# Start of a gated cross-attention and mixture-of-experts kernel: a key mask transposed on TensorE, reordered loads and key-table reads

## The chip, the cores and the metric

The kernel runs on one core of one Trainium2 chip. The metric is the device time of one execution in microseconds. Three runs of the kernel before gave 542.15, 542.91 and 543.58; the median is 542.91.

## What is computed

```
h   = layernorm(x)                                   # x: 2 x 1024 x 256
q, k, v = h @ Wq.T + bq, ctx @ Wk.T + bk, ctx @ Wv.T + bv     # ctx: 2 x 154 x 256, 16 heads of 16
s   = where(mask == 0, -1e9, q k^T / 4)              # mask: 1024 x 154, the same for all heads
x   = x + tanh(g_xattn) * (softmax(s) v @ Wo.T + bo)
probs = softmax(layernorm(x) @ Wg)                   # 8 experts, the best 2 of each token
y   = gelu(row @ W1[e] + b1[e]) @ W2[e] + b2[e]      # at most 538 rows of each expert
x   = x + tanh(g_ffn) * (gated sum of the two y)
```

## The kernel before, in words

**Order of the work.** The 2048 tokens are four chunks c of 512 (QC), each four tiles of 128 (QT). Attention goes over the four chunks; in each, a step j of eight handles one pair of heads. After that the eight experts follow. The order of every engine is written out by hand, one program for each engine, tied by semaphores.

**Tables.** To keep float32 accuracy with bfloat16 products, keys and queries are split into a high and a low part. The key projection (L1133 to L1138 on TensorE, L584 on ScalarE, L872 on VectorE) gives `khl`, which SyncE writes to DRAM (L340) and reads back in another layout into `ks` (six DMAs, L343 to L348, rows of 154 keys, 308 bytes). The queries of a chunk go the same way: `queries` (L1020), `q_high` (L508), `q_low` (L708), two writes, and three reads into `qs` (`q_bounce`, L350). For chunk 0 ScalarE's queue issues the two writes (L592); SyncE waits for them, and reads.

**Maxima and shift.** TensorE makes scores with queries in rows (`row_products`, L1028: first an identity times the mask `mq`, then queries times keys), VectorE takes the maxima of both heads. For chunk 0 that is `first_score_rows` (L1038) and `first_maxes` (L714), 16 reductions of two tiles. `m_halves` (L732) and `shift_rows` (L1056) turn the maxima into rows of `qs`, ScalarE copies them (`m_rows`, L525), SyncE spreads them over the pairs (`m_spread`, L363). For chunk c + 1 the same is done in steps 3 to 7 of chunk c.

**Scores.** `scores` (L1063) makes scores with keys in rows: identity times `mt`, then keys times queries, in three parts of 103 rows. `exps` (L543) is on ScalarE, `lows` (L745) on VectorE, `values` (L1076) on TensorE. `mt` is the mask with keys in rows; VectorE makes it at L881 from `mti`, a transposed integer mask of 1344 KB that GpSimd's queue loads (L422). `mq` is made at L878 from `mqi`.

**Values of the context.** `own_values(b)` (L1125 on TensorE, L843 on VectorE) projects values of batch b; it comes after the first maxima for b = 0, and at step 2 of chunk 0 for b = 1.

**Layer norm.** `norm_x(c)` (L702) uses GpSimd for the inverse root (`rsqrt`, L425) and writes `xn`, which TensorE transposes (`transposes("xt", c, ...)`, L1007) at step 0 of the chunk before, and `queries` uses at step 1. `add_bias` (L429) on GpSimd adds the output bias times the gate to x.

**Queues.** SyncE loads x of chunk 0, the identity, Wq, the mask and `shift_sel`, and after the first q_bounce chunk 2 of x, Wo and chunk 3. GpSimd loads four small constants, chunk 1 of x, the transposed mask, then `b2`. ScalarE loads the context, Wk, `small`, three more constants, the rest of the context and Wv. VectorE waits for three side constants (L864) before it makes `idb`, the bfloat16 identity (L866). Two of PSUM's banks are shared in a fixed turn (`misc_turns`, L52): a user waits until the one two before it is released.

```
            pe.wait_ge(s_ctx, 48)            # L1133: keys first, then the transposes of x
            ...
            pe.wait_ge(s_qin, 48)            # L1145: query table
            pe.wait_ge(s_kin, 16 * 8)        # key table and shift_sel
            first_score_rows()
            shift_rows(0)
            pe.wait_ge(s_wv, 48)
            own_values(0)
            pe.wait_ge(s_setup, 3)           # L1151: mt
```

Of the kernel before, what the change touches and what calls it, by code (L numbers as in the profile page):

```python
# [17 lines left out]
KEYS = 154  # L18
# [7 lines left out]
P = 128  # L26
# [22 lines left out]
MROWS = 112  # L49


def misc_turns():  # L52

    order = [("k", 0), ("k", 1), ("xt", 0, 0), ("xt", 0, 1), ("q", 0, 0), ("q", 0, 1)]
    order += [("m", 0)] + [("v", i) for i in range(3)]
# [15 lines left out]
def misc_uses(c, j):  # L71
# [5 lines left out]
    if c == 0 and j == 2:  # L77
        out += [("v", i) for i in range(3, 6)]
    if c >= 1:
        out += post_uses(c - 1, j)  # L80
# [19 lines left out]
def build(nc, a):  # L100
    ctx = ExitStack()
    with ctx:
# [40 lines left out]
        half = small[:, 24:28]  # L143
# [7 lines left out]
        mqi = sb("mqi", [P, 8, KEYS], I32)  # L151
        mti = sb("mti", [P, 3, S], I32)
        mq = sb("mq", [P, 8, KEYS], BF16)
# [50 lines left out]
        s_cpool = sem("s_cpool")  # L204
        s_mask, s_maskt = sem("s_mask"), sem("s_maskt")
        s_setup = sem("s_setup")
# [6 lines left out]
        s_kin = sem("s_kin")  # L213
# [34 lines left out]
        def released(name):  # L248
# [4 lines left out]
                    "m": (s_m0, c + 1), "at": (s_att, KD * c + k + 1), "wo": (s_x2, 2 * c + k + 1),  # L253
# [24 lines left out]
        def side_constants(eng):  # L278

            eng.wait_ge(s_side, 16 * 3)  # L280
# [26 lines left out]
        xg = view("xg", mti, [SLOT, 2, ST5, XW], F32)  # L307
# [16 lines left out]

        @block.sync
        def _(sp):
# [7 lines left out]
            sp.dma_start(mqi[:], a["mask"].rearrange("(t p) k -> p t k", p=P)).then_inc(s_mask, 16)  # L334
            for b in range(B):
                sp.dma_start(ks[96:128, b, :, 0:PK], a["shift_sel"].bitcast(BF16)).then_inc(s_kin, 16)

# [3 lines left out]
            sp.wait_ge(s_kout, 32)  # L341
            sp.wait_ge(s_zero, 1)
            for g in range(3):  # L343
                src = kq[1 if g == 2 else 0]
                for par in range(2):
                    v = src.rearrange("(j r) (b n) -> r b j n", r=2 * DK, b=B)
                    sp.dma_start(ks[g * 32 + par * DK:g * 32 + (par + 1) * DK, :, :, par * KEYS:(par + 1) * KEYS],
                                 v[par * DK:(par + 1) * DK]).then_inc(s_kin, 16)  # L348
# [24 lines left out]
            q_bounce(0)  # L373
            load_x(2)
# [37 lines left out]
        def _(pool):  # L412
            pool.dma_start(b1T[:], a["b1T"]).then_inc(s_cpool, 16)
            pool.dma_start(tokid[:], a["tokid"]).then_inc(s_cpool, 16)
# [14 lines left out]
            def add_bias(c):  # L429

                pool.wait_ge(s_xn, QT * (c + 1))
                if c == 0:
                    pool.wait_ge(s_setup, 1)
# [890 lines left out]
```

## Time and profile before

| what | value |
|---|---|
| median of 3 runs | 542.91 us |
| profiled execution, its own time | 544.45 us |
| its span in the trace | 542.6 us |
| PE, DVE, ACT, POOL busy | 77%, 63%, 29%, 28% of the span |
| mean granted TensorE clock | 0.871 of full |
| DMA | 52.21 MB, mean 96 GB/s; share 0.8 to 1.0 in the first 20 us |

PE is TensorE, DVE VectorE, ACT ScalarE, POOL GpSimd, SP SyncE; SPq, ACTq and POOLq are their instructions that issue DMAs. Times are from the start of the span. "Idle before" is what the engine waited for. The granted clock of 1.00 stands for 2.4 GHz, 0.50 for 1.2 GHz. The chain of waits is followed back from the last instruction, at each step to what released it.

### The profile page before, as it was taken

What the parts mean: (1) busy time and instruction counts of PE and PEld (TensorE: products, weight loads), DVE (VectorE), ACT (ScalarE), POOL (GpSimd) and SP (SyncE); (2) the same over time, 40 slices, a digit from 0 to 9 for tenths busy, and PEclk for the clock granted to TensorE, in tenths of its full rate; (3) what the DMA queues carried; (4) which work ended last, traced back from release to release, by engine and by line L of the source; (5) the groups of instructions that cost most, each with busy time, mean ns of one, the idle gap of its engine ahead of it and who ended that gap; (6) DMA issues with size and microseconds to landing.
All of it is one profiled execution on the core that took longest, in us unless ns stands there. A gap on an engine that the chain in (4) does not pass through costs nothing.

```text
span 542.6 us, 8670 instructions
## 1 busy us (share of the span) xinstructions
PE 416.1 (77%) x3336; PEld 323.8 (60%) x3336; DVE 339.7 (63%) x810; ACT 156.1 (29%) x337; POOL 152.5 (28%) x124
## 2 busy tenths in 40 slices
PE   3318979797956796976640199999999999999890
PEld 1104645464634564665530179898989898979790
DVE  3538789877686787866446048485848484848420
ACT  1100523542334333544110151414141415050500
POOL 6240001301117200520504103334434343434342
PEclk9858889898877997788565589999999999999996
DMA  8990146225722500220211311818282718161221
GB/s 233 231 244 15 30 126 221 77 74 147 239 64 72 138 1 1 68 69 1 80 39 49 112 42 15 211 24 216 32 211 28 215 22 218 19 178 21 26 26 17
DMA packets 46227, 52.21 MB, mean 96 GB/s; under 512 B 11304, under 2 KB 42494, under 8 KB 45848
## 3 DMA queue, kind: packets, MB, share of 16 engines
q1 hardware_dynamic: 26288, 28.69, 18.7%
q0 software_dynamic: 14528, 16.77, 14.7%
q10 hardware_dynamic: 5376, 6.27, 3.8%
q8 instruction: 23, 0.38, 0.3%
q14 instruction: 12, 0.10, 0.1%
HBM read 37.57 MB, written 18.20 MB: 103 GB/s over the span
## 4 chain that ended last, share of the span: by engine, by line
PE 56%; DVE 14%; POOL 8%; DMA 8%; issue 7%; ACT 2%; SPq 1%; ACTq 1%; POOLq 1%; DVEq 0%
PE ps L1222 9%; PE ps L1223 8%; PE ps L1242 7%; PE ps L1244 7%; PE ps L1243 6%; POOL expert_rows L453 6%; PE ps L1033 4%; DVE pl L686 4%; PE ps L1017 4%; PE ps L1035 3%; DMA qs<-q_high 2%; DMA k_low<-khl 2%; PE ps L1072 2%; PE ps L1011 2%; PE ps L1073 2%
## 5 line engine op out<-in xcount | busy, mean ns | idle before, releaser
L1244 PE MATMUL ps<-w,p 128*108 128x256 bf16 (+1 forms) x320 | 88.1, 275 | 0.0
L646 ACT ACTIVATE x<-ps,b1c 128x270 f32<-128x270 f32 x112 | 48.3, 482 | 128.7 <-PE ps L1222 128.7
L1242 PE MATMUL ps<-w,x 128*108 128x256 bf16 (+1 forms) x280 | 77.3, 276 | 1.8 <-DVE p L686 1.7
L1243 PE MATMUL ps<-qs,x 128*108 128x256 bf16 (+1 forms) x280 | 75.7, 270 | 0.0
L686 DVE TENSOR_TENSOR p<-x 128x538 bf16<-128x538 f32 x56 | 40.3, 720 | 48.1 <-ACT x L646 48.1
L1222 PE MATMUL ps<-ks,w 128*128 128x270 bf16 x256 | 67.9, 284 | 1.9 <-DVE ks L686 1.9
L1223 PE MATMUL ps<-ks,w 128*128 128x268 bf16 x256 | 67.0, 284 | 0.0
L1033 PE MATMUL ps<-mq,idb 128*128 128x308 bf16 x128 | 42.7, 338 | 29.1 <-DMA qs<-q_high 27.9
L686 DVE TENSOR_TENSOR pl<-p 103x1536 bf16<-103x1536 f32 x32 | 56.8, 1777 | 10.7 <-ACT p L549 10.7
L500 POOL DMA_INDIRECT out_y<-ou,idt x20 | 40.4, 2018 | 80.9 <-DVE ou L972 62.1
L453 POOL DMA_INDIRECT expert_rows<-xs,dsti x32 | 33.9, 1060 | 95.4 <-DVE xs L830 87.0
L500 POOL DMA_INDIRECT out_y<-xs,idt x20 | 40.1, 2005 | 71.5 <-DVE xs L972 63.7
L549 ACT ACTIVATE p<-ps 103x512 f32<-103x512 f32 x96 | 51.9, 600 | 12.1 <-PE ps L1073 10.9
L728 DVE TENSOR_REDUCE nm<-ps 128x2 f32<-128x308 f32 x96 | 42.0, 474 | 15.1 <-PE ps L1035 10.8
L686 DVE TENSOR_TENSOR qs<-w 128x256 bf16<-128x256 f32 x128 | 45.1, 415 | 0.0
L1033 PEld LDWEIGHTS ps<-mq,idb 128*128 128x128 bf16 x128 | 13.5, 106 | 50.7 <-issue 20.2
L1072 PE MATMUL ps<-mt,idb 103*103 103x512 bf16 x96 | 42.7, 444 | 0.0
L1073 PE MATMUL ps<-qs,ks 128*103 128x512 bf16 x96 | 42.1, 438 | 0.0
L1035 PE MATMUL ps<-ks,qs 96*128 96x308 bf16 x128 | 41.6, 330 | 0.0
L1244 PEld LDWEIGHTS ps<-w,p 128*108 128x108 bf16 (+1 forms) x320 | 40.3, 126 | 0.0
L1088 PE MATMUL ps<-vs,p 103*128 103x66 bf16 x384 | 37.1, 206 | 3.4 <-ACT ou L558 1.7
L1242 PEld LDWEIGHTS ps<-w,x 128*108 128x108 bf16 (+1 forms) x280 | 35.8, 128 | 3.5 <-DVE p L686 3.0
(138 smaller groups left out, 769.3 us busy)
## 6 DMA issues: line engine op xcount, KB each, us to landing
w<-in_W SPq DMA_DIRECT2D x12, 1024.0 KB, 7.1
expert_rows<-in_empty POOLq DMA_DIRECT2D x8, 546.4 KB, 4.8
w<-in_W ACTq DMA_DIRECT2D x4, 1024.0 KB, 7.6
mti<-expert_rows SPq DMA_DIRECT2D x8, 438.8 KB
qs<-q_high SPq DMA_DIRECT2D x8, 256.0 KB, 5.0
out_y<-x SPq DMA_DIRECT2D x4, 512.0 KB, 4.2
x<-in_x SPq DMA_DIRECT2D x3, 512.0 KB, 8.5
mti<-in_maskT POOLq DMA_DIRECT2D x1, 1344.0 KB, 16.7
```

What stands on the lines that cost most here:

```text
L453: pool.indirect_dma_start(out=rows, out_offset=bass.IndirectOffsetOnAxis(ap=dsti[:, k, t:t + 1].bitcast(U32), axis=0), in_=xs[:, c % 2, i, ...
L500: pool.indirect_dma_start(out=a["out"], out_offset=bass.IndirectOffsetOnAxis(ap=idt[0:n, e % 2, t:t + 1].bitcast(U32), axis=0), in_=yb[e % ...
L686: return dve.tensor_tensor(eng_out, full_, hi(full_), ALU.subtract)
L1033: pe.matmul(o.rearrange("p (h k) -> p h k", h=2), idb[:], mq[:, qt:qt + 1, :].to_broadcast([P, 2, KEYS]), start=True, stop=False)
L1035: return pe.matmul(o, qs[0:96, c % 2, j, i * P:(i + 1) * P], ks[0:96, b, j, 0:2 * KEYS], start=False, stop=True)
L1072: pe.matmul(o, idb[0:ROWS, 0:ROWS], mt[:, t, q0:q0 + QC], start=True, stop=False)
L1073: pe.matmul(o, ks[:, b, j, t * ROWS:(t + 1) * ROWS], qs[:, c % 2, j, :], start=False, stop=True).then_inc(sc_full[t], 1)
L1222: ma = pe.matmul(ps[:, H_BANK[b0], 0:CA], l, r[:, 0:CA], start=(n == 0), stop=(n == 5))
L1223: mb = pe.matmul(ps[:, H_BANK[b1], 0:CB], l, r[:, CA:CAP], start=(n == 0), stop=(n == 5))
L1242: pe.matmul(o, hh, wh, start=(m == 0), stop=False)
L1243: pe.matmul(o, hh, wl, start=False, stop=False)
L1244: mm = pe.matmul(o, hlo, wh, start=False, stop=(m == HM - 1))
```

## The change

- Before the loop, TensorE transposes `mq` in pieces of 103 columns (12 transposes for the first half of the tokens, `mask_columns(0)`), and ScalarE copies them to `mt`; the other half follows at step 4 of chunk 0. The transposed mask, its DMA and its VectorE conversion are gone. `mq` now holds 309 columns (the keys twice, and one more), made by two instructions.
- TensorE starts with the transposes of x, then keys, queries, `own_values(0)`, `mask_columns(0)`, and then the first score rows. VectorE takes `own_values(0)` ahead of `first_maxes`; `norm_x(1)` and the side constants follow `m_halves`.
- Chunk 1 of x and `shift_sel` are issued by SyncE after `q_bounce(0)`; chunks 2, 3 and Wo wait until the query table has landed, and so does `b2` on GpSimd's queue (which now also waits for rsqrt(1)).
- The six reads of the key table are shared: three on SyncE's queue, three on GpSimd's.
- `half` is a tile set by GpSimd, no longer a part of the loaded `small`; two of GpSimd's memsets follow rsqrt(0), the one of `vs` is gone. GpSimd's small loads, and two of ScalarE's, are issued after rsqrt(0). The transposed-mask buffer, whose space the experts' rows used, is replaced by a smaller one that the integer mask shares.

```diff
@@ -46,13 +46,12 @@
-MROWS = 112
...
-    order = [("k", 0), ("k", 1), ("xt", 0, 0), ("xt", 0, 1), ("q", 0, 0), ("q", 0, 1)]
-    order += [("m", 0)] + [("v", i) for i in range(3)]
+    order = [("xt", 0, 0), ("xt", 0, 1), ("k", 0), ("k", 1), ("q", 0, 0), ("q", 0, 1)]
+    order += [("v", i) for i in range(3)] + [("mt", 0, t) for t in range(3)] + [("m", 0)]
@@ -76,6 +75,8 @@
+    if c == 0 and j == 4:
+        out += [("mt", 1, t) for t in range(3)]
@@ -148,9 +148,10 @@
-        mqi = sb("mqi", [P, 8, KEYS], I32)
-        mti = sb("mti", [P, 3, S], I32)
-        mq = sb("mq", [P, 8, KEYS], BF16)
+        xgbuf = sb("xgbuf", [P, 2 * ST5 * XW], F32)
+        mqi = xgbuf[:, 0:8 * KEYS].bitcast(I32).rearrange("p (t k) -> p t k", t=8)
+        mq = sb("mq", [P, 8, PK + 1], BF16)
+        half = sb("half", [P, QT], F32)
@@ -277,7 +278,7 @@
-            eng.wait_ge(s_side, 16 * 3)
+            eng.wait_ge(s_side, 16 * 2)
@@ -322,6 +323,15 @@
+        def read_keys(q, par):
...
+            q.wait_ge(s_kout, 32)
+            q.wait_ge(s_zero, 2)
+            for g in range(3):
+                v = kq[1 if g == 2 else 0].rearrange("(j r) (b n) -> r b j n", r=2 * DK, b=B)
+                q.dma_start(ks[g * 32 + par * DK:g * 32 + (par + 1) * DK, :, :, par * KEYS:(par + 1) * KEYS],
+                            v[par * DK:(par + 1) * DK]).then_inc(s_kin[par], 16)
@@ -331,21 +341,11 @@
-            sp.dma_start(mqi[:], a["mask"].rearrange("(t p) k -> p t k", p=P)).then_inc(s_mask, 16)
-            for b in range(B):
-                sp.dma_start(ks[96:128, b, :, 0:PK], a["shift_sel"].bitcast(BF16)).then_inc(s_kin, 16)
...
+            sp.dma_start(mqi, a["mask"].rearrange("(t p) k -> p t k", p=P)).then_inc(s_mask, 16)
...
-            sp.wait_ge(s_kout, 32)
-            sp.wait_ge(s_zero, 1)
-            for g in range(3):
-                src = kq[1 if g == 2 else 0]
-                for par in range(2):
-                    v = src.rearrange("(j r) (b n) -> r b j n", r=2 * DK, b=B)
-                    sp.dma_start(ks[g * 32 + par * DK:g * 32 + (par + 1) * DK, :, :, par * KEYS:(par + 1) * KEYS],
-                                 v[par * DK:(par + 1) * DK]).then_inc(s_kin, 16)
+            read_keys(sp, 0)
@@ -371,6 +371,10 @@
+            load_x(1)
+            for b in range(B):
+                sp.dma_start(ks[96:128, b, :, 0:PK], a["shift_sel"].bitcast(BF16)).then_inc(s_sel, 16)
+            sp.wait_ge(s_qin, 48)
@@ -410,27 +414,18 @@
-            pool.dma_start(b1T[:], a["b1T"]).then_inc(s_cpool, 16)
-            pool.dma_start(tokid[:], a["tokid"]).then_inc(s_cpool, 16)
-            pool.dma_start(dumpf[:], a["dump"]).then_inc(s_cpool, 16)
-            pool.dma_start(wgf[:], a["Wg"].rearrange("(k p) e -> p k e", p=P)).then_inc(s_cpool, 16)
+            pool.memset(half[:], -0.5).then_inc(s_zero, 1)
...
-            pool.memset(mp[:].rearrange("p a b -> p (a b)").bitcast(U32), 0).then_inc(s_zero, 1)
-            pool.memset(vs[:].rearrange("p b t j v -> p (b t j v)").bitcast(U32), 0).then_inc(s_zero, 1)
-            pool.memset(carry[:].bitcast(U32), 0).then_inc(s_zero, 1)
-            pool.dma_start(x[:, QT:2 * QT, :], a["x"][QC:2 * QC, :].rearrange("(t p) d -> p t d", p=P)).then_inc(s_x[1], 16)
-            pool.dma_start(mti[0:MROWS], a["maskT"]).then_inc(s_maskt, 16)
-            constants(pool)
...
-                pool.tensor_tensor(out[:], src[:], half, ALU.pow).then_inc(done, 1)
+                pool.tensor_tensor(out[:], src[:], half[:], ALU.pow).then_inc(done, 1)
...
-                    pool.wait_ge(s_setup, 1)
+                    pool.wait_ge(s_bo, 1)
@@ -454,9 +449,20 @@
+            pool.wait_ge(s_zero, 1)
...
+            pool.memset(mp[:].rearrange("p a b -> p (a b)").bitcast(U32), 0).then_inc(s_zero, 1)
+            pool.memset(carry[:].bitcast(U32), 0).then_inc(s_zero, 1)
+            pool.dma_start(boB[:], bcast(a["bo"], P)).then_inc(s_side, 16)
+            pool.dma_start(trif[:], a["before"]).then_inc(s_side, 16)
+            pool.dma_start(b1T[:], a["b1T"]).then_inc(s_cpool, 16)
+            pool.dma_start(tokid[:], a["tokid"]).then_inc(s_cpool, 16)
+            pool.dma_start(dumpf[:], a["dump"]).then_inc(s_cpool, 16)
+            pool.dma_start(wgf[:], a["Wg"].rearrange("(k p) e -> p k e", p=P)).then_inc(s_cpool, 16)
+            read_keys(pool, 1)
...
+            pool.wait_ge(s_qin, 48)
@@ -529,6 +535,12 @@
+            def mask_columns(h):
+                for t in range(3):
+                    wait_full(act, ("mt", h, t))
+                    act.activation(mt[:, t, h * QC:(h + 1) * QC], bank(("mt", h, t)).bitcast(BF16)[0:ROWS, 0:QC],
+                                   ACT.Copy).then_inc(s_mt, 1)
@@ -573,27 +585,28 @@
-            act.dma_start(trif[:], a["before"]).then_inc(s_side, 16)
-            act.dma_start(boB[:], bcast(a["bo"], P)).then_inc(s_side, 16)
-            act.dma_start(bvB[:], bcast(a["bv"], P)).then_inc(s_side, 16)
+            act.dma_start(wv[:], a["WvT"].rearrange("(k p) n -> p k n", p=P)).then_inc(s_wv, 16)
...
-            act.dma_start(wv[:], a["WvT"].rearrange("(k p) n -> p k n", p=P)).then_inc(s_wv, 16)
+            act.dma_start(bvB[:], bcast(a["bv"], P)).then_inc(s_bv, 16)
...
+            turn("xt", xt, s_xt, 0)
...
-            turn("xt", xt, s_xt, 0)
...
+            mask_columns(0)
...
+                    if c == 0 and j == 4:
+                        mask_columns(1)
@@ -734,7 +747,7 @@
-                    dve.wait_ge(s_zero, 2)
+                    dve.wait_ge(s_zero, 3)
@@ -861,13 +874,7 @@
-            side_constants(dve)
-            dve.wait_ge(s_tanh, 1)
-            mark(dve.tensor_copy(idb[:], idf[:]))
-            mark(dve.tensor_copy(trib[:], trif[:]))
-            mark(dve.memset(onesb[:], 1.0))
-            dve.tensor_scalar(boB[:], boB[:], tgx, None, ALU.mult).then_inc(s_setup, 1)
-            settle()
+            dve.tensor_copy(idb[:], idf[:]).then_inc(s_idb, 1)
@@ -875,15 +882,22 @@
-            dve.tensor_scalar(mq[:], mqi[:], 0, -BIG, ALU.is_equal, ALU.mult).then_inc(s_setup, 1)
-            norm_x(1)
-            dve.wait_ge(s_maskt, 16)
-            dve.tensor_scalar(mt[:], mti[0:ROWS], 0, -BIG, ALU.is_equal, ALU.mult).then_inc(s_setup, 1)
+            for o, src in ((mq[:, :, 0:2 * KEYS].rearrange("p t (h k) -> p t h k", h=2),
+                            mqi.unsqueeze(2).to_broadcast([P, 8, 2, KEYS])),
+                           (mq[:, :, 2 * KEYS:PK], mqi[:, :, 0:PK - 2 * KEYS])):
+                dve.tensor_scalar(o, src, 0, -BIG, ALU.is_equal, ALU.mult).then_inc(s_mq, 1)
...
+            dve.wait_ge(s_bv, 16)
+            own_values(0)
...
+            norm_x(1)
+            side_constants(dve)
...
-            dve.wait_ge(s_zero, 3)
-            own_values(0)
+            dve.wait_ge(s_tanh, 1)
+            dve.tensor_scalar(boB[:], boB[:], tgx, None, ALU.mult).then_inc(s_bo, 1)
+            mark(dve.tensor_copy(trib[:], trif[:]))
+            mark(dve.memset(onesb[:], 1.0))
@@ -1030,8 +1044,7 @@
-                pe.matmul(o.rearrange("p (h k) -> p h k", h=2), idb[:],
-                          mq[:, qt:qt + 1, :].to_broadcast([P, 2, KEYS]), start=True, stop=False)
+                pe.matmul(o, idb[:], mq[:, qt, 0:2 * KEYS], start=True, stop=False)
@@ -1059,6 +1072,14 @@
+            def mask_columns(h):
...
+                for t in range(3):
+                    o = begin(("mt", h, t)).bitcast(BF16)
+                    for i in range(QT):
+                        mm = pe.transpose(o[0:ROWS, i * P:(i + 1) * P], mq[:, h * QT + i, t * ROWS:(t + 1) * ROWS], idb[:])
+                    finish(("mt", h, t), mm)
@@ -1130,25 +1151,29 @@
+            constants(pe)
+            pe.wait_ge(s_xn, QT)
+            transposes("xt", 0, lambda i, k: xn[:, i, k * P:(k + 1) * P])
...
-            constants(pe)
-            pe.wait_ge(s_xn, QT)
-            transposes("xt", 0, lambda i, k: xn[:, i, k * P:(k + 1) * P])
...
-            pe.wait_ge(s_setup, 2)
+            pe.wait_ge(s_wv, 48)
+            own_values(0)
+            pe.wait_ge(s_idb, 1)
+            pe.wait_ge(s_mq, 2)
+            mask_columns(0)
...
-            pe.wait_ge(s_kin, 16 * 8)
+            for par in range(2):
+                pe.wait_ge(s_kin[par], 16 * 3)
...
-            pe.wait_ge(s_wv, 48)
-            own_values(0)
-            pe.wait_ge(s_setup, 3)
+            pe.wait_ge(s_mt, 3)
+            pe.wait_ge(s_sel, 16 * B)
@@ -1177,6 +1202,10 @@
+                    if c == 0 and j == 4:
+                        mask_columns(1)
+                    if c == 1 and j == 0:
+                        pe.wait_ge(s_mt, 6)
```

## Rows read from the trace of the kernel before

**Rows 1.** The chain of waits, start to 76 us: start, length in us, what.
```profile
13.67 0.90 DVE khl L874 x2
...
14.99 10.77 DMA k_low<-khl
...
31.20 7.47 DMA qs<-q_high
...
53.21 0.40 PE ps L1060 x4
53.60 4.29 PE ps L1130 x12
...
61.43 3.45 PE ps L1017 x8
...
66.81 2.50 DMA q_low<-qhl
...
70.19 5.02 DMA qs<-q_high
```

**Rows 2.** Timeline, start to 61 us, engines mixed: start, length, engine, line, operation, idle before.
```profile
4.37 1.41 DVE L691 BATCH_NORM_STATS2 st<-x 128x6 f32<-128x256 f32 x4 [4.37 <-DMA x<-in_x]
...
8.69 4.47 PE L1137 MATMUL ps<-ctxT,wk 128*128 128x308 f32 x8 [8.69 <-DMA wk<-in_WkT]
...
9.41 0.20 ACT L583 ACTIVATE small<-small 128x2 f32<-128x2 f32 x1 [0.73 <-DMA small<-in_small]
...
14.26 1.07 PE L1011 MATMUL ps<-idf,xn 128*128 128x128 f32 x8 [1.09 <-DVE khl L874]
...
20.54 0.75 DVE L711 SCALAR_TENSOR_TENSOR qhl<-ps,small,qhl 128x512 bf16<-128x512 f32 x1 [0.96 <-ACT qhl L513]
21.20 0.79 DVE L878 TENSOR_SCALAR mq<-mqi 128x1232 bf16<-128x1232 int32 x1
...
21.75 1.06 ACTq L592 DMA_DIRECT2D q_low<-qhl  x1
...
25.79 2.55 SPq L347 DMA_DIRECT2D ks<-k_high  x4
...
38.77 0.42 PE L1033 MATMUL ps<-mq,idb 128*128 128x308 bf16 x1 [18.99 <-DMA qs<-q_high]
...
55.06 0.43 DVE L849 TENSOR_TENSOR vf<-ps,bvB 103x256 f32<-103x256 f32 x1 [1.91 <-PE ps L1130]
...
60.49 1.75 DVE L686 TENSOR_TENSOR pl<-p 103x1536 bf16<-103x1536 f32 x1
```

**Rows 3.** DMA view, whole run: issues, their count, KB each, median us from issue to landing.
```profile
mti<-in_maskT POOLq DMA_DIRECT2D x1, 1344.0 KB, 16.7
...
qs<-qs SPq DMA_DIRECT2D x4, 224.0 KB, 3.1
...
ks<-k_high SPq DMA_DIRECT2D x4, 77.0 KB, 5.8
...
q_low<-qhl ACTq DMA_DIRECT2D x1, 256.0 KB, 5.3
```

**Rows 4.** A window of 5 us: busy time of each engine, granted clock, DMA share, GB/s.
```profile
40.00:45.00 5.00, 5.00 (x24) 3.07 (x23) 4.09 (x6) 0.00 (x0) 0.00 (x0) 0.58 0.27 86
```

**Rows 5.** The chain of waits at the start of chunk 1.
```profile
100.51 1.41 DVE st L691 x4
...
105.12 1.51 PE ps L1011 x8
106.63 0.43 PE ps L1072
```

**Rows 6.** Timeline of DVE in steps 3 to 6 of chunk 0.
```profile
82.06 3.89 DVE L728 TENSOR_REDUCE nm<-ps 128x2 f32<-128x308 f32 x8
85.88 1.75 DVE L686 TENSOR_TENSOR pl<-p 103x1536 bf16<-103x1536 f32 x1
```

**Rows 7.** Source line L699, 20 to 36 us: durations in ns, least, median, most.
```profile
L699 DVE TENSOR_SCALAR xn<-x,mv,rstd x4: 401/410/3132, 25.1 to 28.8; 128x256 f32<-128x256 f32 x4
```

More of the change, by code:

```diff
@@ L142, in build @@
         rank = small[:, 8:16]
-        half = small[:, 24:28]
         ctxT = sb("ctxT", [P, KD, B, PK], F32)
@@ L203, in build @@
         s_x = sems("s_xin", NCH)
-        s_cpool = sem("s_cpool")
-        s_mask, s_maskt = sem("s_mask"), sem("s_maskt")
-        s_setup = sem("s_setup")
+        s_cpool, s_bv = sem("s_cpool"), sem("s_bv")
+        s_mask, s_mq, s_mt = sem("s_mask"), sem("s_mq"), sem("s_mt")
+        s_idb, s_bo, s_sel = sem("s_idb"), sem("s_bo"), sem("s_sel")
         s_zero = sem("s_zero")
@@ L212, in build @@
         s_kout = sem("s_kout")
-        s_kin = sem("s_kin")
+        s_kin = sems("s_kin", 2)
         s_v = sem("s_v")
@@ L252, in released @@
             return {"k": (s_kl, c + 1), "v": (s_vf, c + 1), "xt": (s_xt, KD * c + k + 1), "q": (s_ql, KD * c + k + 1),
-                    "m": (s_m0, c + 1), "at": (s_att, KD * c + k + 1), "wo": (s_x2, 2 * c + k + 1),
+                    "m": (s_m0, c + 1), "mt": (s_mt, 3 * c + k + 1), "at": (s_att, KD * c + k + 1), "wo": (s_x2, 2 * c + k + 1),
                     "x2t": (s_x2t, KD * c + k + 1), "lg": (s_lg, c + 1), "pos": (s_pmk, c + 1)}[kind]
@@ L306, in build @@
         w2l = view("w2l", qs, [P, 2, HM, D], BF16, 2 * KD * HID)
-        xg = view("xg", mti, [SLOT, 2, ST5, XW], F32)
+        xg = xgbuf[0:SLOT].rearrange("p (a t c) -> p a t c", a=2, t=ST5)
         xgt = view("xgt", ks, [P, KD, CAP], F32)
@@ L1274 @@
     mask = np.asarray(mask_1x1xSxS2_ik1).reshape(S, KEYS)
-    maskT = mask.T
-    three = np.concatenate([maskT, maskT, maskT[0:PK - 2 * KEYS]], axis=0).reshape(3, ROWS, S)
-    rowsT = np.zeros((MROWS, 3, S), mask.dtype)
-    rowsT[0:ROWS] = three.transpose(1, 0, 2)
     small = np.zeros((P, 128), f)
@@ L1287 @@
     small[:, 19:22] = (r >= KEYS) & (r < 2 * KEYS)
-    small[:, 24:28] = -0.5
     sel = np.zeros((2, HEADS, PAIRS, PK), np.uint16)
@@ L1298 @@
         "mask": mask,
-        "maskT": rowsT,
         "WqT": np.asarray(L0_xattn_Wq).T, "WkT": np.asarray(L0_xattn_Wk).T,
```

## Prediction

> **What bounds the start now.** I read the page first: TensorE is busiest at 77%, but its slices 5 to 7 are nearly empty, so no engine bounds the start. The chain of waits [rows 1] says what does: key table to DRAM (10.77 us), read back, query table read (7.47), then the first maxima. The timeline [rows 2] gives the hole: TensorE's first score product starts at 38.77 after 18.99 us idle, released by the query table, though the low queries were ready at 21.3 (20.54 + 0.75). From there the chain runs through the maxima, the shift rows (53.21), the value products (4.29) and, at 61.43, the queries of chunk 1, whose own trip through DRAM ends at 75.21 and starts the maxima of chunk 1 [rows 1]. So what the change is worth is read at three places: when the first scores start, how far the queries of chunk 1 lie behind the shift rows (8.2 us now), and what is added until chunk 0 ends. Everything later starts from these, with no wait on a fixed time, so I carry a shift to the end one for one.
>
> **1. The first scores.** x has landed at 4.4, and a layer norm takes 4.6 us from its first statistic to the transposes where nothing disturbs it (100.51 to 105.12, [rows 5]); x is normalised at 9.0. The transposes also wait for `small`, which lands at 9.4 from a place in its queue that doesn't change [rows 2]. So they start at 9.4, not 14.26. Their half-done bank must be copied before keys may use it: 11.2. Key products took 4.47 as TensorE's first work; I keep that: 15.6. A copy and a subtraction of 0.5 each [rows 1, 2] put the low keys at 16.7, **2.2 later** than now. Queries then take 3.6, copy and subtraction 1.4: 20.6, against 21.3 now.
>
> The gain is in the tables. Now key writes share the queues with a transposed mask that took 16.7 us to land [rows 3]; the query writes land 5.3 after issue, at 27.1, and SyncE, which waited for the keys until 25.8 and then spent some 4 us on six issues (2.55 for four, [rows 2]), issues the last query read at 31.2 [rows 1]. Without the 1344 KB and chunk 1's 512 KB, the key writes should land about 3 to 4 after issue (2.50 is the row for an empty queue [rows 1], 10.77 the crowded one; I take the empty one and a little, since the remaining start loads should be through by 16): 20.7. Each queue then issues three reads, about 2 us, beside the query writes, which I let land between 2.5 and 5.3: 24.8. SyncE is free by 22.7 and issues three query reads until 26.2; landing takes 5.0 (quiet) to 7.5 (behind the key reads, [rows 1]). Chunk 1 and `shift_sel` are queued right behind; I take 5.3. First scores at **31.5, that is 7.3 earlier**; ends 29.5 and 34.
>
> *Two queues.* The reads cost 0.6 of issue each on SyncE, and 5.8 to land [rows 3]; halving the issue saves about 2 us of a stretch in which the keys, ready near 27, are not last. So it is worth nothing by itself in this sum. The Trainium skill, "DMA: Bandwidth & Descriptors", section "Issuing engines are not separate DMA queues", says the same harder: a second issuing engine saves sequencer time only, and its transfers interleave on the same 16 engines. By that rule GpSimd's reads come between the query writes; that is my late-table case below.
>
> *In the gap.* VectorE makes `mq` at 20.6: twice the columns of an operation of 0.79 [rows 2], so 1.4 to 2.8. Then its share of the values, 5.4 us (now 55.1 to 60.5, [rows 2]), until 28; TensorE's part is fed by it. Twelve transposes (four took 0.40 [rows 1]) and three copies follow each bank's release, to 28.5. All is hidden by the gap until 31.5; without that cover some 3 us would show. The 1.75 us conversion of the transposed mask, gone, was hidden as well.
>
> **2. The maxima.** 38.77 to 53.21, 14.4 us. TensorE's clock was 0.58 of full from 40 to 45 after the long idle [rows 4], and the first five maxima waited on it. It is idle again for about 3 us before, after thin work. I keep 14.4 (0; it could give back 1.5).
>
> **3. From shift rows to the queries of chunk 1.** Now: value products 4.29, then scores, transposes, scores, together 8.2. The value products are gone, so the first scores start 3.4 earlier, but `norm_x(1)` now stands behind the maxima on VectorE, and the transposes need it. The copy of this is chunk 1's start [rows 5]: 4.6 of norm, transposes 1.51, six score products of 0.43, so 8.7: **0.5 later**. The spread of shift rows (3.1, [rows 3]) ends before. 0.43 and 1.51 are prices of the low clock (1.2 GHz): now all twelve score products, the transposes and the rest fit into 8.2 - 4.29 = 3.9. At the high clock the same pieces cost about half, an estimate of 1.0 and 1.3: 4.6 + 1.0 + 1.3 = 6.9, a gain of 1.3. TensorE would be idle two us behind the maxima and two more for the norm, which is what went before the low clock in rows 5, so I take +0.5. GpSimd's rsqrt, and the small VectorE pieces behind the norm (about 0.7), lie in front of `lows`, which has to be done only by the first value product.
>
> GpSimd's eight bias additions now start after the norm, about 5 us behind the shift rows. When they ran beside a norm, one instruction of 0.41 took 3.13 [rows 7]. They should be over before VectorE is needed at once; 0, at most +2.7.
>
> **4. Mask columns of the second half.** Twelve transposes (1.2) and the wait for a bank's copy (0.6) go into step 4. Steps 3 to 6 are VectorE's: eight maxima 3.89 and `lows` 1.75 without a gap [rows 6]. While `lows` runs TensorE has 1.75 to do 1.3 us of scores and refill two banks; with 1.8 more it is late by 0.6 after the slack. **+0.6** (0 to 1.8).
>
> **Sum.** -7.3 + 0 + 0.5 + 0.6 = -6.2 on the profiled execution's 544.45: 538.2. That execution stands 1.5 above the median of the runs, so **536.7** for the median.
>
> **Rivals.**
> *Clock stays up* (chance 0.17). Against it: idle stretches of two us or more stood ahead of each low window I read. For it: less idle before the first scores than 19 us. Then step 3 gives -1.3 and part of the 1.5 in step 2: 534.2, at best 532.5.
> *Query table late* (0.15). Key reads of 308-byte rows from two queues between the query writes, and chunk 1 behind the reads: writes land after 5.3 and reads after 7.0. First scores at about 34: -4.8 + 1.1, 539.2, at worst 540.5.
> *Given back in chunk 0* (0.07). The table is late and the queries of chunk 1 also run at the low clock, 6.9 for 3.45 [rows 1]: -4.8 + 1.1 + 3.45, 542.7. The change then does what it says in the start and the total doesn't show it.
> *GpSimd's key reads last* (0.06), the slower side. They are issued behind its six small loads, from about 21 to 23.4. If they land like the one big GpSimd load of the start, 16.7 after issue [rows 3], the first scores wait until 40.1: +1.3 + 1.1, 545.3. It is slower as soon as these reads land after 37.7. Against it: 5.8 for the same reads on SyncE, and an emptier queue.
>
> **How the numbers follow.** Forecast 0.55, its own range 535 to 538.5. About 0.3% (1.6 us) is what a measurement of this kernel can tell from no change. Faster: 0.55 + 0.17 + 0.15 = 0.87; same 0.07; slower 0.06. The range takes in the clock case and the late table, 532.5 to 540.5, and leaves out the last two.
>
> **What the new profile would show.** Right: transposes of x before keys, from about 9.4; low keys near 16.7; key writes landing within 4 us; query reads issued near 25; first score product near 31.5 and still released by the query table; no value products behind the shift rows; chunk 1's queries 8.7 behind them; a VectorE gap of about 0.6 in step 5 of chunk 0. Wrong: the first scores released by the key table, by the `mq` or mask pieces, or by VectorE's values; the norm of chunk 1 stretched by GpSimd; or the gain of the start not found again at the end of chunk 0 (then step 3 or 4 is mis-sized) or at the end of the run (then my one-for-one carry fails).

## The result, and the profile after

| | before | after |
|---|---|---|
| median of 11 runs each, one chip | 542.88 us (541.26 to 545.57) | 538.78 us (536.15 to 541.34) |
| profiled execution; span | 544.45; 542.6 | 536.15; 534.3 |
| time against before | 1 | 0.9913, 95% interval 0.9888 to 0.9938 |

The change takes 4.1 us off by the medians; the interval of the ratio allows 3.4 to 6.1. The forecast was 536.7 with a range of 532.5 to 540.5: inside it, faster as said, and by the medians a third of the forecast gain of 6.2 didn't come. Medians here and below are over all executions; ratios and their intervals are over the fast ones alone, which leaves out 848.74 of before on the third chip, 548.64 of `load_back` and 552.51 of `values_late`.

A trap comes first. The two profiled executions differ by 8.3 us, twice what the medians do: the one of after is its fastest run, the one of before lies above its median. So I profiled both kernels a second time (spans 543.3 and 538.9, 4.4 apart, as the medians are) and read every difference in both pairs.

This is the chain of waits of after, from the start to the first row of chunk 1 (start, length in us, what); it answers to [rows 1]:

```profile
2.78 6.43 DMA small<-in_small
...
9.26 1.97 PE ps L1025 x8
...
19.97 4.57 DMA q_low<-qhl
...
25.49 6.14 DMA qs<-q_high
31.67 0.44 PE ps L1047
...
45.74 1.41 DVE st L704 x4
...
50.43 1.97 PE ps L1025 x8
...
54.26 3.45 PE ps L1031 x8
```

The key table has left the chain. It begins with `small`, as the forecast had it (9.26 against 9.4; in the second profile of after x's norm ends the wait instead, at 9.1), and goes through x's transposes, the queries and their tables. Between the maxima and the queries of chunk 1 stands the norm (45.74) in place of the value products. The timeline of after answers to [rows 2] (start, length, engine, line, operation, idle before and what ended it):

```profile
11.15 2.94 PE L1161 MATMUL ps<-ctxT,wk 128*128 128x308 f32 x8
...
14.69 0.54 DVE L881 SCALAR_TENSOR_TENSOR khl<-ps,small,khl 128x308 bf16<-128x308 f32 x1 [0.50 <-ACT khl L597]
...
19.43 1.57 DVE L888 TENSOR_SCALAR mq<-xgbuf 128x2464 bf16<-128x2464 int32 x2
...
25.47 1.09 ACT L541 ACTIVATE mt<-ps 103x512 bf16<-103x512 bf16 x2 [1.16 <-PE ps L1081]
...
31.67 0.44 PE L1047 MATMUL ps<-mq,idb 128*128 128x308 bf16 x1 [6.01 <-DMA qs<-q_high]
```

The key products take 2.94 and the low keys are ready at 15.2. The first score product starts at 31.67, 7.1 earlier than the 38.77 of [rows 2], still released by the query table; `mq` (1.57 for both halves), the values and the first half of the mask columns (the last copies end at 26.6) are done before it. The DMA view of the first 34 us, after, answers to [rows 3] (issues, count, KB each, median us from issue to landing):

```profile
k_high<-khl SPq DMA_DIRECT2D x1, 154.0 KB, 2.2
k_low<-khl SPq DMA_DIRECT2D x1, 154.0 KB, 2.8
...
ks<-k_low POOLq DMA_DIRECT2D x1, 77.0 KB, 3.9
```

**Where the gain goes.** The ledger gives how much earlier than before each point of after comes, in the first and in the second pair of profiles. Its stations are the starts of the named instructions; a scatter is one of GpSimd's indirect writes of rows to the experts, of which every chunk has a group.

| station | first pair (before, after) | second pair (before, after) |
|---|---|---|
| first score product | 7.1 (38.77, 31.67) | 7.7 (40.22, 32.48) |
| shift rows | 7.3 (53.21, 45.88) | 7.5 (54.37, 46.90) |
| queries of chunk 1 | 7.2 (61.27, 54.09) | 7.4 (62.66, 55.22) |
| first score row of chunk 1 | 7.1 (75.25, 68.13) | 7.2 (76.95, 69.77) |
| norm at the end of chunk 0 | 5.5 (100.51, 95.03) | 6.1 (102.78, 96.66) |
| first scatter | 8.7 (160.94, 152.20) | 6.1 (162.65, 156.55) |
| last scatter | 8.9 (299.49, 290.64) | 4.9 (300.11, 295.18) |
| span | 8.3 (542.6, 534.3) | 4.4 (543.3, 538.9) |

The start brings 7.1 to 7.7 and keeps it to the first row of chunk 1. From there to the end of chunk 0 the first pair loses 1.6 and the second 1.1; step 4 of chunk 0, where the second half of the mask columns stands, takes 1.1 of it. What follows is the same program on both sides, and it wanders: the stretch between the end of chunk 0 and the first scatter took 60.4 and 59.9 us before, 57.2 and 59.9 after, and 58.2 to 60.2 in the ten variants below. The 57.2 made the first profile of after look so good. The mean granted clock in it was 0.91, against 0.86 in the same stretch of the second profile (window and its length, busy PE, PEld, DVE, ACT, POOL in us, granted clock, DMA share, GB/s):

```profile
95.03:152.20 57.17, 45.09 (x400) 30.01 (x401) 47.40 (x111) 21.41 (x45) 9.43 (x12) 0.91 0.41 127
```

```profile
96.66:156.55 59.89, 48.08 (x400) 31.54 (x401) 47.67 (x111) 21.85 (x45) 9.42 (x11) 0.86 0.39 121
```

The two profiles are of one kernel, so this can't be booked to the change, and the second pair, which agrees with the medians, doesn't show it.

The step with the mask columns on VectorE, after; it answers to [rows 6]:

```profile
75.51 3.89 DVE L741 TENSOR_REDUCE nm<-ps 128x2 f32<-128x308 f32 x8
...
82.04 3.90 DVE L741 TENSOR_REDUCE nm<-ps 128x2 f32<-128x308 f32 x8 [0.97 <-PE ps L1048]
```

From one block of maxima to the next it is 6.53 (82.04 - 75.51), where the undisturbed step is 5.5: VectorE waits 0.97 for TensorE.

### The profile page after: what moved, and what is told of

Its sections match the earlier page's. It is cut to its first block, busy times and chain, and to the rows that moved or that the text cites. A ratio compares the mean times of both kernels' runs of the same rounds, so it can differ in the third digit from the quotient of the medians.

```text
span 534.3 us, 8724 instructions
## 1 busy us (share of the span) xinstructions
PE 417.7 (78%) x3360; PEld 325.8 (61%) x3360; DVE 335.6 (63%) x810; ACT 159.2 (30%) x343; POOL 154.5 (29%) x127
## 4 chain that ended last, share of the span: by engine, by line
PE 55%; DVE 14%; DMA 8%; POOL 8%; issue 7%; ACT 2%; SPq 1%; POOLq 1%; ACTq 1%; DVEq 0%
PE ps L1251 9%; PE ps L1252 9%; PE ps L1271 7%; PE ps L1273 7%; PE ps L1272 6%; POOL expert_rows L448 6%; PE ps L1047 4%; DVE pl L699 4%; DMA qs<-q_high 3%; PE ps L1031 3%; PE ps L1048 3%; DMA q_low<-qhl 2%; PE ps L1025 2%; DVE nm L732 2%; PE ps L1093 1%
## 5 line engine op out<-in xcount | busy, mean ns | idle before, releaser
L699 DVE TENSOR_TENSOR p<-x 128x538 bf16<-128x538 f32 x56 | 40.3, 720 | 48.7 <-ACT x L659 48.7
L699 DVE TENSOR_TENSOR pl<-p 103x1536 bf16<-103x1536 f32 x32 | 56.8, 1777 | 9.5 <-ACT p L561 9.5
L741 DVE TENSOR_REDUCE nm<-ps 128x2 f32<-128x308 f32 x96 | 42.5, 474 | 14.2 <-PE ps L1048 9.7
L699 DVE TENSOR_TENSOR qs<-w 128x256 bf16<-128x256 f32 x128 | 45.2, 415 | 0.0
L1093 PE MATMUL ps<-mt,idb 103*103 103x512 bf16 x96 | 41.6, 434 | 0.8 <-ACT qs L535 0.8
L1094 PE MATMUL ps<-qs,ks 128*103 128x512 bf16 x96 | 40.8, 425 | 0.0
L1110 PE MATMUL ps<-vs,pl 103*128 103x66 bf16 x384 | 37.8, 208 | 0.0
```

The costliest lines, as they stand in the source:

```text
L699: return dve.tensor_tensor(eng_out, full_, hi(full_), ALU.subtract)
```

## The experiments

Each edit is against after unless said. Each run is compared with the kernel before on the same chip (medians 542.59, 543.39 and 544.91 on the three used), so ratios are compared across chips, not microseconds; on the second chip a second copy of before stood at 1.0005 (0.9981 to 1.0028), which is how well such a ratio is known. After itself was run again on the first of them only.

**Both kernels again.** No edit.

> The changed kernel once more, with a new profile. Theory: the start is fixed (first score product within 0.5 us of 31.7, chunk 1's first score product within 1 us of 68.1), while later anchors (the first scatter to the expert rows, 8.7 us earlier in the first profile) wander by 1 to 3 us with the stretches in which TensorE's clock is low; ratio 0.989 to 0.994. Rival, that the start itself varies from run to run: the first score product moves by over 1.5 us between the two profiles, as much as the runs' times do.

> The kernel before against itself, with a new profile: it tells how far two profiles of one kernel lie apart at fixed anchors. Theory: first score product at 38.8 within 0.7, chunk 1's first at 75.3 within 1, ratio 1.000 within 0.003, span anywhere from 540 to 544 with the difference made after 100 us, where stretches of low clock fall differently. Rival: the start varies by over 1.5 us.

Measured: after 539.34, ratio 0.9922 (0.9893 to 0.9952); before 544.19. The two profiles of before start their first score product 1.5 apart, those of after 0.8; the first row of chunk 1 came 1.6 later in the second profile of after. So the expectation of 0.5 for the start was too tight, and a difference under about 1 us at a station of one profile isn't evidence alone. The gain comes out again as -4.4 in the spans.

**All mask columns in the gap.** `mask_in_gap`:

```
             mask_columns(0)
+            mask_columns(1)
...
-                    if c == 0 and j == 4:
-                        mask_columns(1)
```

> The mask columns of the second half of the tokens are transposed and copied right behind the first half, in the gap before the query table lands, not in step 4 of chunk 0. Theory: they end near 28.5 us, before the first scores at 31.7, so nothing shows there; VectorE's 0.97 us gap in step 5 of chunk 0 is gone, the step is 5.5 long again, not 6.5, and the kernel is 1.0 us faster than the changed one. Rival, that the step was long for another reason (the clock, or POOL's work): the gap stays at 0.5 us or more.

Measured: 536.78, ratio 0.9878 (0.9852 to 0.9904), against 0.9922 for after on this chip. Its timeline of VectorE:

```profile
76.01 3.89 DVE L738 TENSOR_REDUCE nm<-ps 128x2 f32<-128x308 f32 x8
...
81.48 3.89 DVE L738 TENSOR_REDUCE nm<-ps 128x2 f32<-128x308 f32 x8
```

The step is 5.47 again and the first score product isn't later (30.99). So the second half cost its 1.05, and the gap had room for it. The median fell by 2.6, more than that; the intervals of the two just overlap, and the rest is inside the wandering.

**The norm of chunk 1 in the gap as well.** `norm_in_gap`: x(1) is loaded behind the key writes, and the norm goes ahead of the first maxima:

```
 ... mask_in_gap, and:
+            load_x(1)
             read_keys(sp, 0)
...
             own_values(0)
-            first_maxes()
-            m_halves(0)
             norm_x(1)
...
+            first_maxes()
+            m_halves(0)
```

> As mask_in_gap, and chunk 1 of x is loaded right behind the key table's writes, and its norm with the side constants comes ahead of the maxima on VectorE. Theory: the norm runs from about 26.5 to 31.5 and is hidden but for 0 to 0.5 us; the transposes no longer wait for it, the queries of chunk 1 start 5.9 to 6.5 us behind the shift rows, not 8.4, bound by the spread of shift rows (3.1 us from issue), so 2 us faster than mask_in_gap and 3 us faster than the changed kernel, ratio 0.984 to 0.988. Rival, that 512 KB more ahead of the tables delays them: the first scores come 1 to 2 us later and eat the gain.

Measured: **534.3**, ratio 0.9837 (0.9805 to 0.9869), the best median and ratio of all, 8.3 below before on its chip. The timeline, VectorE and TensorE:

```profile
27.22 1.40 DVE L701 BATCH_NORM_STATS2 st<-x 128x6 f32<-128x256 f32 x4
...
30.46 1.38 DVE L709 TENSOR_SCALAR xn<-x,mv,rstd 128x256 f32<-128x256 f32 x4 [1.22 <-POOL rstd L420]
...
31.93 0.44 PE L1044 MATMUL ps<-mq,idb 128*128 128x308 bf16 x1 [2.63 <-DMA qs<-q_high]
...
49.81 1.91 PE L1022 MATMUL ps<-idf,xn 128*128 128x128 f32 x8
...
53.48 2.74 PE L1028 MATMUL ps<-xt,wq 128*128 128x512 f32 x6
```

The norm ends by 31.8 and delays nothing. The queries then lie 7.6 behind the shift rows (53.48 - 45.91), not the 5.9 to 6.5 expected: with the norm gone, TensorE itself sets this stretch (busy 6.79 of 7.57), most of it at its low clock (score products 0.43 apart until the last three, transposes 1.91). The gain over `mask_in_gap` is 0.75 at these stations and at the end of chunk 0 (94.46 to 93.71).

**One queue for the key reads.** `one_queue`:

```
             read_keys(sp, 0)
+            read_keys(sp, 1)
...
-            read_keys(pool, 1)
```

> All six key-table reads are on SyncE's queue again, the rest as in the changed kernel. Theory (the key table isn't last, but SyncE must be free for the query reads): SyncE issues six reads from 18.5 to about 22.7, still before the query writes land at 24.5, so the query reads start at the same time and the first score product is at 31.7 within 0.7: two queues bring nothing, ratio as the changed kernel's. Rival (two queues matter): the query reads are queued behind more key reads on the same rings and land 1.5 us or more later.

Measured: 538.37, ratio 0.9918 (0.9892 to 0.9944), the same as after; the first score product at 31.52. Its chain of waits:

```profile
24.50 0.54 SPq L360
...
25.58 5.89 DMA qs<-q_high
```

SyncE is busy with its sixth key read until 24.4, issues the query reads at once, and they come no later than with two queues (25.49). The query write lands 3.5 after issue here, where it took 4.6 and 5.8 in the two profiles of after. It would fit that the time saved on SyncE's sequencer comes back as reads between the writes, but it isn't shown: over the other variants, all with two queues, the same write took 2.9 to 6.1. The Trainium skill ("DMA: Bandwidth & Descriptors", section "Issuing engines are not separate DMA queues") says that a second issuing engine saves sequencer time only and its transfers interleave on the same engines; these traces agree in so far as the second queue brings no earlier start (31.67 and 32.48 with it, 31.52 without).

**The 1344 KB load again.** `load_back` lets GpSimd load the transposed mask at the start into a buffer that nobody reads; `load_back_later` does it behind the first rsqrt, at 7.5 us. Both add a load to the work of the kernel.

```
+        unused = sb("unused", [P, 3, S], I32)
...
+            pool.dma_start(unused[0:112], a["maskT"]).then_inc(s_unused, 16)
```

> The changed kernel with the 1344 KB load of a transposed mask issued by GpSimd again, early, into a tile that nothing reads: extra work, the result is not touched. Theory (the load crowded the key and query writes): key writes land 5 us or more after issue, not 2.5, and the first score product comes at 35 to 38; the kernel loses 3 to 6 us against the changed one. Rival (the reordering made the gain, not the bytes): the first score product stays within 1 us of 31.7.

> The 1344 KB load again, into a tile that nothing reads (extra work), but issued behind the first rsqrt, near 7.5 us, where the kernel before had it at 8.5, since at 3 us it also pushed the landing of the small constants from 9.2 to 12.3 and with it the first transpose. Theory (its bytes crowd the tables' writes): the transposes start at 9.3 as in the changed kernel, the low keys land 5 us or more after issue, the first score product is at 34 to 36. Rival (only the delay of the small constants made the earlier loss): 32.5 or earlier.

Measured: 541.31, ratio 0.9973 (0.9945 to 1.0001), and 538.08, ratio 0.9904 (0.9876 to 0.9932). The chains of waits, the early load first:

```profile
2.78 9.51 DMA small<-in_small
```

```profile
19.97 2.94 DMA q_low<-qhl
...
23.85 7.17 DMA qs<-q_high
```

The early load costs 2.2 in the start (first score product at 33.86), but not where I had looked: it delays `small` by 3.1 (9.51 for 6.43), the transposes come later by that, and query trips that are 1.4 shorter give part of it back. It has landed at 15.1, before the key writes are issued (19.1), so that these land 2.4 and 2.9 after issue tells nothing about a load beside them. With the later load the first score product is at 31.06: it costs nothing. The DMA view of `load_back_later`:

```profile
unused<-in_maskT POOLq DMA_DIRECT2D x1, 1344.0 KB, 10.6
...
k_low<-khl SPq DMA_DIRECT2D x1, 154.0 KB, 4.5
```

4.5 for 2.8 us. But this run doesn't put the load where before had it. Its DMA queues, first from 10 to 15 us, then from 16 to 19 (q0 carries GpSimd's transfers, q1 SyncE's, q10 ScalarE's, as their bytes show; packets, MB, share of the 16 engines' time):

```profile
q0 software_dynamic: 94, 1.16, 80.6%
```

```profile
q1 hardware_dynamic: 506, 0.29, 41.7%
q0 software_dynamic: 206, 0.26, 39.3%
```

1.16 MB of the load's 1.38 had moved by 15 us, before the key writes were issued at 15.3 and 15.7. Their own 0.32 MB moved almost entirely behind it, so neither of these two runs tests the load beside the key writes.

**The holds.** `not_held` issues x(2), Wo, x(3) and GpSimd's `b2` (1024 KB) without waiting for the query table; `sync_not_held` lets only SyncE's three go:

```
-            sp.wait_ge(s_qin, 48)
             load_x(2)
...
+            pool.dma_start(b2B[:], bcast(a["b2"], P)).then_inc(s_b2, 16)
             rsqrt(1, ve, rstd, s_ve, s_rstd)
-            pool.wait_ge(s_qin, 48)
-            pool.dma_start(b2B[:], bcast(a["b2"], P)).then_inc(s_b2, 16)
```

> Chunks 2 and 3 of x and Wo are issued right behind chunk 1, and b2 right behind the key reads on GpSimd's queue, without waiting for the query table. Theory: b2's 1024 KB then run beside the query table's writes and reads: the last query read lands 7 to 8.5 us after issue, not 6.1, and the first score product comes 1.5 to 3 us later. Rival (a load behind the table on the queues costs it nothing): within 0.5 us of 31.7.

> Only SyncE's loads of chunks 2 and 3 of x and Wo are issued without the wait for the query table; b2 stays held. Theory (b2 was the one that cost, since it ran beside the query writes, while loads behind the table on the same queue have 6 us to go anyway): the first score product at 32 to 33, the kernel within 1 us of the changed one. Rival (loads behind the table on its own queue stretch its landing): the last query read lands 7 us or more after issue, first score product at 33.5 or later.

Measured: 542.54, ratio 0.9985 (0.9956 to 1.0013), so without the holds most or all of the gain is gone; and 538.62, ratio 0.9894 (0.9868 to 0.992), as after. The chains of waits, `not_held` first:

```profile
20.54 6.14 DMA q_low<-qhl
...
27.63 6.78 DMA qs<-q_high
```

```profile
20.63 4.84 DMA q_low<-qhl
...
26.42 5.30 DMA qs<-q_high
```

With `b2` beside the query tables the write takes 6.14 and the last read 6.78, and the first score product comes at 34.46, the latest of all variants. Neither duration is outside what other variants without `b2` show (5.80 for the write in the second profile of after, 7.17 for the read in `load_back_later`); both late together is. SyncE's own loads, queued behind the reads on the same queue, do no harm (31.76). So the hold that pays is GpSimd's. How it pays stands only in part in the traces: 2.7 of the roughly 5 us between the two ratios stand at the first score product, and at the end of chunk 0 the two profiles are 0.9 apart.

**Keys ahead of x.** `keys_first` restores the old order on TensorE (keys, then transposes of x).

```
+            constants(pe)
+            pe.wait_ge(s_xn, QT)
+            transposes("xt", 0, lambda i, k: xn[:, i, k * P:(k + 1) * P])
             pe.wait_ge(s_wq, 16)
```

> TensorE takes the keys ahead of the transposes of x again, on ScalarE the copies in the same order; the rest as in the changed kernel. Theory: keys from 8.7 to 13.2 at the low clock, transposes to 14.4, queries to 19.2, low queries at 20.6, not 19.5 to 19.9, so the first score product comes 0.5 to 1.2 us later. Rival (the order matters more, as the whole remaining difference of some 3 us to the kernel before): 2 us or more later. Second rival (the key table becomes earlier and the order is free): within 0.3 of 31.9.

Measured: 536.17, ratio 0.9847 (0.9819 to 0.9875), first score product 31.64. Its chain of waits:

```profile
21.66 3.22 DMA q_low<-qhl
...
25.82 5.77 DMA qs<-q_high
```

The low queries are ready 1.7 later, but the query write then lands in 3.22, as the key reads are nearly through (the last lands at 23.8, the write at 24.9). The order is worth nothing in the start. The total is if anything better than after's, from four runs; at the end of chunk 0 its profile stands at 94.44 (after: 95.03 and 96.66), but its span of 537.3 is no better, and why stays open.

**Values behind the maxima.** `values_late` puts chunk 0's values back behind the first maxima; the norm of chunk 1 comes behind them.

```
             first_maxes()
             m_halves(0)
+            dve.wait_ge(s_bv, 16)
+            own_values(0)
             norm_x(1)
```

> The changed kernel with the values of batch 0 behind the maxima again, on TensorE and on VectorE. Theory: the first scores are not moved (31.7 within 0.5). Behind the shift rows VectorE has 5.4 us of values and then the norm of chunk 1, so the queries of chunk 1 start 12 to 14 us behind the shift rows, not 8.4: slower than the changed kernel by 4 to 5.5 us. Rival (the values were hidden beside other work there, only TensorE's 4.3 us in the way): 1 us or less.

Measured: 545.52, ratio 1.0047 (1.0023 to 1.0071), slower than before. The timeline, TensorE and VectorE:

```profile
45.85 4.36 PE L1151 MATMUL ps<-wv,ctxT 128*103 128x256 f32 x12
...
53.40 1.40 DVE L704 BATCH_NORM_STATS2 st<-x 128x6 f32<-128x256 f32 x4
...
62.41 3.73 PE L1031 MATMUL ps<-xt,wq 128*128 128x512 f32 x8
```

The start is as early as ever (31.52), and the queries of chunk 1 lie 16.9 behind the shift rows, where after has 8.2 to 8.3: more than the 12 to 14 expected, since the values (7.5, from TensorE's first product at 45.9 to the norm at 53.4) now precede the norm, and the six score products of 0.43 still follow. The late norm is affordable only because the values moved ahead.

**Queries of chunk 1 among the first score rows.** `queries_early` is `norm_in_gap` with the transposes and queries of chunk 1 between the score rows of chunk 0:

```
+                    if u == 6:
+                        pe.wait_ge(s_xn, QT * 2)
+                        transposes("xt", 1, ...)
+                    if u in (9, 12):
+                        queries(1, ((u - 9) // 3,))
```

> norm_in_gap, and the transposes and queries of chunk 1 are put between the first score rows (behind pairs 6, 9 and 12 of 16), their low parts at maximum 12 and behind m_halves, their trip through DRAM beside steps 0 to 2 of chunk 0. Theory (the chain from the shift rows over the queries to the second query table is what bounds chunk 0): the shift rows come 1 to 2.5 us later, since TensorE has 0.3 us of slack for each pair of tiles, but TensorE no longer stands idle for the table before chunk 1's first score rows, which start about 15 us behind the shift rows, not 22: 3.5 to 6 us faster than norm_in_gap, ratio 0.973 to 0.978. Rival (VectorE's values and lows bound these steps as well, with 0.9 us of slack before): 0 to 1 us faster.

Measured: 536.05, ratio 0.9873 (0.9829 to 0.9917), not better than `norm_in_gap`. The first row of chunk 1 came at 63.75, 4.1 earlier, and little of it is left: 1.45 at the end of chunk 0 (92.26 for 93.71), 0.3 in the span, nothing in the median. VectorE's timeline, `queries_early` and then `norm_in_gap`:

```profile
65.67 1.75 DVE L707 TENSOR_TENSOR pl<-p 103x1536 bf16<-103x1536 f32 x1
67.34 2.49 DVE L751 TENSOR_REDUCE nm<-ps 128x2 f32<-128x308 f32 x5
```

```profile
65.58 1.75 DVE L696 TENSOR_TENSOR pl<-p 103x1536 bf16<-103x1536 f32 x1
68.60 0.99 DVE L738 TENSOR_REDUCE nm<-ps 128x2 f32<-128x308 f32 x2 [1.27 <-PE ps L1045]
```

VectorE starts its values of batch 1 at the same time in both (60.2) and ends `lows` at 67.4 and 67.3. Only then can it take the maxima of chunk 1: `norm_in_gap` waits 1.27 for them there, `queries_early` doesn't. So of 4.1 us by which the table is earlier, VectorE's own work leaves about 1.3 to win, not the 3.5 to 6 expected.

## Why the prediction was right or wrong

**The start: right in its end, not in its working.** Forecast -7.3 (31.5), measured -7.1 and -7.7 (31.67, 32.48). The chain was as said: transposes at 9.26 (9.4), the query table as releaser, everything in the gap hidden. Two terms were off and cancelled, which was luck. The keys took 2.94 (3.65 in the second profile) where I kept the 4.47 of [rows 2], so low keys were ready at 15.2, not 16.7, and low queries at 19.5, not 20.6. The tables took more: the write 4.6 (5.8 in the second profile), not 4.2, so that it landed at 24.6 (24.8), and the last read, issued at 25.5 for 26.2, took 6.1, not 5.3.

**Why the key writes are quick: half told.** I wrote "without the 1344 KB and chunk 1's 512 KB, the key writes should land about 3 to 4 after issue". They landed in 2.2 and 2.8 (2.6 and 3.3 in the second profile). The queues of before from 15 to 20 us, while its key writes waited (packets, MB, share of the engines' time):

```profile
q0 software_dynamic: 113, 0.93, 86.4%
q10 hardware_dynamic: 112, 0.11, 12.2%
q1 hardware_dynamic: 106, 0.06, 7.8%
```

The three queues move about as many packets each, but GpSimd's, which carry chunk 1 of x and the mask, are some 8 KB on average and take 86% of the time, so SyncE's queue moves 0.06 MB in 5 us. In after, in the same window, it has the engines to itself and moves both key writes:

```profile
q1 hardware_dynamic: 551, 0.32, 21.0%
```

So the loads that I named were what the engines were busy with. What I had left out is that the key writes weren't next on SyncE's queue. Two `shift_sel` loads of 154.5 KB were issued on it ahead of them. The DMA view of before, first 34 us:

```profile
ks<-in_shift_sel SPq DMA_DIRECT2D x2, 154.5 KB, 17.0
```

The second of them took 21.2 us, from 4.0 to 25.2, and it is what SyncE's queue was still moving in that window; `k_high`, issued behind it at 14.6, landed at 24.0 and `k_low` at 25.8. The change takes away both, the large packets beside and the load ahead. That these two together made the 10.8 is read from the traces; no run puts either back beside the key writes, so which part each has stays open.

**What the mask load does cost** I had not seen: early in the start it holds `small` back by 3.1, when `small` begins the chain. In before the mask load was issued at 8.5, when `small` had all but landed (9.4).

**Two queues worth nothing, GpSimd's reads not last: right**, by `one_queue`. **Maxima 14.4: right** (14.2 and 14.4).

**Shift rows to queries of chunk 1, +0.5 expected: +0.15 and 0 measured** (8.2 and 8.3 between the stations of the ledger; 7.8 to 8.9 in the seven variants that keep this order). It came out near, but by two errors that cancel. I had read the 1.51 of [rows 5] as the low clock's price of eight transposes; all at the low clock they take 1.97. And the clock came back among the six score products, which took 1.9 and 2.0 in all, not 2.6. The bias additions were harmless.

**Mask columns, +0.6 expected: +1.05 measured.** The mechanism was right (TensorE late behind `lows`) and the size off, inside the 0 to 1.8 given. `mask_in_gap` removes it.

**One for one to the end: this step failed.** -6.1 at the end of chunk 0 in the pair that matches the medians became -4.4. The second pair loses 1.2 before the last scatter and 0.5 behind it; my carry had put both at nothing. The 0.5 is in both pairs: last scatter to end took 243.1 and 243.2 before, 243.7 and 243.7 after. There the moment at which TensorE's clock comes back shows. Windows of 6 us at the start of the experts, second profile of before and second of after (us; busy PE, PEld, DVE, ACT, POOL; granted clock, DMA share, GB/s):

```profile
317.00:323.00 6.00, 6.00 (x48) 4.69 (x47) 2.88 (x4) 4.04 (x11) 0.00 (x0) 0.93 0.12 40
```

```profile
312.00:318.00 6.00, 6.00 (x44) 4.54 (x43) 2.52 (x4) 3.54 (x9) 0.00 (x0) 0.83 0.11 36
```

The high clock (2.4 GHz) is back 8.7 us behind the experts' first transposes in before (309.05 to 317.7) and 9.9 behind in after (303.95 to 313.9): the same work is met by the same clock change a little earlier or later in it. The first pair shows the same, 8.9 behind them in before and 9.9 in after, and in `load_back_later`, where it is 9.2, the last scatter to the end takes 243.2 as in before; `sync_not_held` doesn't fit, with 7.5 and 245.0. That this accounts for the 0.5 is read from the traces, not tried, and the 1.2 between is no more than two profiles of one kernel differ by. My reading is that a shift of the start moves everything, and each later stretch then meets the clock differently; the two profiles of after differ by 2.7 in one such stretch (57.2 and 59.9).

**The offset.** I had put the forecast 1.5 below the profiled execution's sum. Against 542.88, the median of more runs, the sum was -6.2 and the result is -4.1. At the end of chunk 0 the pair that matches the medians stands at -6.1, where the terms of the sum end: what they had wrong cancelled (start 0.4 more, queries of chunk 1 0.4 to 0.5 cheaper, mask columns 0.45 dearer, maxima 0.3 dearer), and the miss lies behind them.

**The rivals.** Clock stays up: fell, 0.43 and 1.97 are the low clock. Query table late: fell in its time, but the second profile of after has a part of it (write 5.8 after issue, first scores at 32.48), and `not_held` has the whole delay (34.46), with `b2` beside the table. Slower side: fell, GpSimd's reads land in 3.9 for `k_low`.

## What to carry to other kernels

Ask of a slow transfer two things: what was issued ahead of it on its own queue, and how large the packets are that the other queues move meanwhile, since a queue gets its turn by packets and not by bytes here. A megabyte beside the short trips that bound a start costs only when it meets one of them, so hold such a load by a wait on the trip and leave harmless ones alone; and when you put a load back to test it, look in the trace whether it met the trip. A gap that a round trip leaves takes all work that needs nothing from it, and the work moved there pays only until the next engine's own work is the bound. Profile both kernels twice before booking a difference of 1% to any step.

## What the runs showed of the hardware that I had not expected

- Three queues with work shared the DMA engines by packets, not by bytes: 113, 112 and 106 packets in 5 us of before (147, 155 and 154 in its second profile), in which one queue moved 0.93 MB and the others 0.11 and 0.06.
- The landing of one 256 KB write of the queries went from 2.9 to 6.1 us over the variants of one start, and from 4.6 to 5.8 between two profiles of one kernel.
- A 1344 KB load on GpSimd's queue held back a 64 KB load on ScalarE's queue by 3.1 us (9.51 for 6.43). The same load issued at 7.6 us held back only what nothing waited for: a 128 KB load on ScalarE's queue took 13.7 us, not 7.9.
- Two profiles of one kernel had spans of 534.3 and 538.9, with the stations of the start within 2 us. One stretch of the same instructions took 57.2 and 59.9, at a mean granted clock of 0.91 and 0.86.
- Eight key products took 4.47 to 4.48 as TensorE's first work (three profiles) and anything from 2.85 to 4.39 behind eight transposes (eleven profiles).
